# Two matrix products of a gated cross-attention and expert kernel by Strassen's seven products instead of eight, and the loop around them regrouped

**Profile.** The page is one execution under the profiler, slowest core; times in us unless marked ns, Lnnn a source line. Parts: engine busy times, 40 slices in busy tenths (PEclk is TensorE's granted clock), DMA queues, the critical chain, the costliest instruction groups (busy, mean ns, idle before and its releaser), DMA issues.

```text
span 548.5 us, 8009 instructions
## 1 busy us (share of the span) xinstructions
PE 538.9 (98%) x2942; PEld 469.5 (86%) x2942; DVE 329.4 (60%) x883; ACT 167.5 (31%) x308; POOL 102.9 (19%) x64
## 2 busy tenths in 40 slices
PE   8999999999999999999999999899999999999997
PEld 7888888888988897888788899799999999999995
DVE  5979115440457797678777889886654444444443
ACT  6664215111422232223222256323222222222210
POOL 2322440000532151123411118311000000000000
PEclk9999999999999999999999999999999999999999
DMA  5553110950093337533723276133222222222002
GB/s 178 173 206 138 41 39 14 375 230 1 22 346 133 122 134 253 217 115 115 268 115 115 115 277 262 76 116 117 94 89 86 77 76 80 84 92 88 39 38 78
DMA packets 26629, 71.73 MB, mean 131 GB/s; under 512 B 2272, under 2 KB 2400, under 8 KB 26608
## 3 DMA queue, kind: packets, MB, share of 16 engines
q1 hardware_dynamic: 26320, 71.18, 35.5%
q10 hardware_dynamic: 288, 0.27, 0.1%
HBM read 54.67 MB, written 16.78 MB: 130 GB/s over the span
## 4 chain that ended last, share of the span: by engine, by line
PE 86%; DVE 11%; issue 2%; DMA 1%; ACT 1%; DVEq 0%; SPq 0%
PE ps L965 26%; PE ps L1060 17%; PE ps L940 16%; PE ps L1086 15%; PE ps L1010 3%; PE ps L995 3%; PE ps L1039 3%; DVE ct L614 1%; PE ps L1068 1%; DVE x_nat L756 1%; DVE rs L632 1%; DVE rs L636 1%; PE ps L1135 1%; DVE bn L618 1%; DVE bn L619 1%
## 5 line engine op out<-in xcount | busy, mean ns | idle before, releaser
L965 PE MATMUL ps<-ct,mt 128*128 128x512 f32 x768 | 179.8, 392 | 1.7 <-DVE ct L614 1.7
L965 PEld LDWEIGHTS ps<-ct,mt 128*128 128x128 f32 x768 | 143.0, 188 | 33.0 <-DVE ct L614 2.5
L1060 PE MATMUL ps<-art,xnt 128*128 128x288 f32 x768 | 107.1, 297 | 0.0
L1060 PEld LDWEIGHTS ps<-art,xnt 128*128 128x128 f32 x768 | 103.2, 189 | 0.3
L940 PE MATMUL ps<-wq,wk 128*128 128x512 f32 x384 | 87.3, 389 | 0.8 <-ACT wq L448 0.8
L1086 PE MATMUL ps<-bt,zgt 128*128 128x512 f32 x360 | 85.9, 394 | 0.0
L940 PEld LDWEIGHTS ps<-wq,wk 128*128 128x128 f32 x384 | 72.0, 188 | 15.8 <-ACT wk L424 0.9
L1086 PEld LDWEIGHTS ps<-bt,zgt 128*128 128x128 f32 x360 | 66.4, 188 | 13.1
L390 POOL TENSOR_TENSOR cn<-c_nat,cn 128x1024 fp32r<-128x1024 f32 x16 | 38.8, 2425 | 119.7 <-ACT cn L495 119.7
L471 ACT ACTIVATE gbuf<-ps,uk 128x512 f32<-128x512 f32 x32 | 22.0, 688 | 114.3 <-PE ps L965 114.2
L376 POOL TENSOR_TENSOR ct<-ct_raw,ct 128x512 fp32r<-128x512 f32 x20 | 27.8, 1417 | 74.8 <-ACT ct L458 74.8
(11 more groups left out here) (101 smaller groups left out, 532.2 us busy)
## 6 DMA issues: line engine op xcount, KB each, us to landing
ct_raw<-in_ctx_t SPq DMA_DIRECT2D x8, 1024.0 KB, 6.8
c_nat<-in_ctx SPq DMA_DIRECT2D x16, 512.0 KB, 4.5
xt<-in_x_t SPq DMA_DIRECT2D x4, 2048.0 KB, 10.7
x_nat<-in_x SPq DMA_DIRECT2D x16, 512.0 KB, 3.4
x_scratch<-x_nat SPq DMA_DIRECT2D x16, 512.0 KB, 2.6
x<-x_scratch SPq DMA_DIRECT2D x16, 512.0 KB, 3.3
out_x<-x SPq DMA_DIRECT2D x15, 512.0 KB, 2.6
wq_raw<-in_wq SPq DMA_DIRECT2D x16, 256.0 KB, 3.4
```

The costliest lines, as they stand in the source:

```text
L965: last = nc.tensor.matmul(ps[:, i % 2, :], mt[:, a, k, i * P:(i + 1) * P], ct[:, c, k, :], start=(k == 0 and q == 0), stop=(k == KD - 1 an ...
L1060: last = nc.tensor.matmul(ps[:, bank + h, 0:ZC], xnt[:, a, k, :], art[:, c, k, h, :], start=(k == 0 and q == 0), stop=(k == KD - 1 and q = ...
```

**Timings so far.**

| | before |
|---|---|
| time, median of 3 runs | 552.56 us (552.44 to 554.01) |
| span of the profiled execution (its own time was not listed) | 548.5 us |
| TensorE (PE) busy | 538.9 us, 98% |
| weight loads (PEld), beside the matmuls | 469.5 us, 86% |
| VectorE (DVE) busy | 329.4 us, 60% |
| ScalarE (ACT) busy | 167.5 us, 31% |
| GpSimd (POOL) busy | 102.9 us, 19% |
| moved by DMA | 71.73 MB, mean 131 GB/s |
| chain that ended last | PE 86%, DVE 11%, issue 2% |

**Computes.**

```python
def _L0_xattn_ref(text, features, Wq, bq, Wk, bk):
    Q = jnp.einsum('btx,dx->btd', text, Wq) + bq
    K = jnp.einsum('bpx,dx->bpd', features, Wk) + bk
    scores = jnp.einsum('btd,bpd->btp', Q, K) * scale          # scale = 1/sqrt(1024)
    attn = jax.nn.softmax(scores, axis=-1)
    return jnp.einsum('btp,bpd->btd', attn, features)

def _L0_ffn_ref(x, A_w, B_w, Wq_w, keys):                      # 64 experts of rank 8, best 16 taken
    q = jnp.einsum('bsd,rd->bsr', x, Wq_w)
    scores = jnp.einsum('bsr,er->bse', q, keys)
    top_vals, top_idx = jax.lax.top_k(scores, TOP_K)
    top_w = jax.nn.softmax(top_vals, axis=-1)
    gate = jnp.sum(jax.nn.one_hot(top_idx, NUM_EXPERTS) * top_w[..., None], axis=-2)
    z = jnp.einsum('bsd,nd->bsn', x, A_w)                      # n = 512
    z_gated = (z.reshape(..., 64, 8) * gate[..., None]).reshape(..., 512)
    return jnp.einsum('bsn,on->bso', z_gated, B_w) * SCALING

x = x + jnp.tanh(g_xattn[0]) * _L0_xattn_ref(_layernorm(x), ctx_4096, Wq, bq, Wk, bk)
x = x + jnp.tanh(g_ffn[0]) * _L0_ffn_ref(_layernorm(x), A_w, B_w, Wq_w, keys)
```

**Patch.** Each of the two products is cut in halves along all three of its dimensions, and its eight block products are replaced by seven products of sums of blocks (the form of Strassen's method that Winograd gave). For G, the two halves of 1,024 tokens are two "pairs" of seven "slots" each; a slot is one 512x512x512 product of 48 matmuls into four PSUM banks, in four chunks of its contraction. The left operands are sums of blocks of M, made once; the right ones are sums of blocks of ctx^T, made and split for each pair (`t1` to `t4`). The seven results are summed into the four blocks of G, which go to DRAM. G is finished for all 2,048 tokens; the attention of the first pair of tiles stands in its last slots. Then one loop runs over eight pairs of tiles and does, for each, experts_in of the pair, attention of the next and experts_out of the one before as seven products of 6 matmuls; the tanh gate and the normalisation of the gates are folded into z. Mean and variance of the rows go from VectorE to ScalarE.

The core of the diff:

```diff
+            def wait_bank(s, b):
+
+                if s == 0:
+                    pe.wait_ge(mt_raw, 8 + b + 1)
+                elif s == 1:
+                    pe.wait_ge(mt_raw, 12 + b + 1)
+                    pe.wait_ge(uv_set, 2)
+                else:
+                    pr, m = divmod(s - 2, 7)
+                    if s == 12 and b == 0:
+                        pe.wait_ge(pt_lo, 1)
+                    pe.wait_ge((p1_set, e_set, c11_set, u2_set, u4_set, c21_set, c12_set)[m], Q4 * pr + b + 1)
+
+            def slot_chunk(s, k):
+                pr, m = divmod(s, 7)
+                if k == 0:
+                    pe.wait_ge(l_lo, Q4 * m + Q4)
+                pe.wait_ge(ring_lo, 4 * s + k + 1)
+                for b in range(Q4):
+                    if k == 0:
+                        wait_bank(s, b)
                     for q, (a, c) in enumerate(HILO):
-                        last = nc.tensor.matmul(ps[:, i % 2, :], mt[:, a, k, i * P:(i + 1) * P], ct[:, c, k, :],
+                        last = nc.tensor.matmul(ps[:, s % 2 * 4 + b, :], lhs[m][:, a, k, b * P:(b + 1) * P],
+                                                ring[:, k, c, :], start=(k == 0 and q == 0),
+                                                stop=(k == Q4 - 1 and q == 2))
+                    if k == Q4 - 1:
+                        last.then_inc(sl_done, 1)
+                if k < Q4 - 1:
+                    last.then_inc(ck_done, 1)
...
-            def experts_out(s, ks=range(KB), first=False):
+            def out_product(p, m):
+                if p == 0:
+                    pe.wait_ge(bt_lo, m + 1)
+                pe.wait_ge(zc_lo, 4 * p + {P1: 1, P7: 3, P2: 3, P6: 4, P5: 4, P4: 4, P3: 4}[m])
+                b = o_banks(m)
                 for q, (a, c) in enumerate(HILO):
-                    for k in ks:
-                        for h in range(2):
-                            last = nc.tensor.matmul(ps[:, 5 + h, :], zgt[:, a, k, :],
-                                                    bt[:, c, k, h * H2:(h + 1) * H2],
+                    for k in range(2):
+                        last = nc.tensor.matmul(ps[:, b, :], zs[:, Z_OF[m], a, k, :], bt[m][:, c, k, :],
+                                                start=(k == 0 and q == 0),
+                                                stop=(k == 1 and q == 2))
+                last.then_inc(o_done, 1)
+
+            slot_chunk(0, 0)
+            biases()
+            for k in range(1, Q4):
+                slot_chunk(0, k)
+            for s in range(1, NS):
+                for k in range(Q4):
+                    slot_chunk(s, k)
+                    if s == 11 and k == 1:
+                        scores(0)
+                    if s == 11 and k == 2:
+                        transpose_probs(0)
+                    if s == 13 and k == 1:
+
+                        pe.wait_ge(rk_in, 32)
+                        pe.wait_ge(c21_set, Q4 * NPR)
+                        for c in range(KD):
+                            last = nc.tensor.matmul(ps[:, 3, c * NE:(c + 1) * NE], rw[:, c * P:(c + 1) * P], kt[:],
+                                                    start=True, stop=True)
+                        last.then_inc(r_done, 1)
+                        attend(0, 0)
+                    if s == 13 and k == 2:
+                        pe.wait_ge(r_lo, 1)
+                        attend(0, 1)
+
+
+            pe.wait_ge(x1_set, 2)
+            transpose_xn(0, 0)
+            transpose_xn(0, 1)
+
+            for p in range(NPAIR + 1):
+                if p < NPAIR:
+                    if p == 0:
+                        pe.wait_ge(ar_lo, KD)
+                        pe.wait_ge(r_lo, 1)
+                    pe.wait_ge(xnt_lo, 4 * p + 2)
+                    experts_in(p, 0, range(0, 8))
+                if p + 1 < NPAIR:
+                    scores(p + 1)
+                if p < NPAIR:
+                    experts_in(p, 0, range(8, 40))
+                if p + 1 < NPAIR:
+                    transpose_probs(p + 1)
+                if p < NPAIR:
+                    experts_in(p, 0, range(40, 48))
+                if p < NPAIR:
+                    pe.wait_ge(xnt_lo, 4 * p + 4)
+                q = p - 1
+                if p + 1 < NPAIR:
+                    attend(p + 1, 0)
+                    if p >= 1:
+                        pe.wait_ge(zr_set, 2 * q + 2)
+                    if p >= 2:
+                        pe.wait_ge(o21_set, q)
+                    attend(p + 1, 1)
+                if p >= 1:
+                    if p >= 2:
+                        pe.wait_ge(o12_set, q)
+                    out_product(q, P1)
+                if p < NPAIR:
+                    if p + 1 < NPAIR:
+                        pe.wait_ge(x1_set, 2 * (p + 1) + 1)
+                    experts_in(p, 1)
+                if p >= 1:
+                    if p + 1 < NPAIR:
+                        pe.wait_ge(x1_set, 2 * (p + 1) + 2)
+                    elif p >= 2:
+                        pe.wait_ge(zr_set, 2 * q + 2)
+                        pe.wait_ge(o21_set, q)
+                    out_product(q, P7)
+                    out_product(q, P2)
+                    pe.wait_ge(op1_set, q + 1)
+                    out_product(q, P6)
+                if p + 1 < NPAIR:
+                    pe.wait_ge(zg_set, 2 * p + 1)
+                    transpose_xn(p + 1, 0)
+                if p >= 1:
+                    pe.wait_ge(oe_set, q + 1)
+                    out_product(q, P5)
+                    pe.wait_ge(o11_set, q + 1)
+                    out_product(q, P4)
+                if p + 1 < NPAIR:
+                    pe.wait_ge(zg_set, 2 * p + 2)
+                    transpose_xn(p + 1, 1)
+                if p >= 1:
+                    pe.wait_ge(ou2_set, q + 1)
+                    out_product(q, P3)
+                if p < NPAIR:
+                    if p + 1 < NPAIR:
+                        pe.wait_ge(pt_lo, p + 2)
+                    transpose_z(p, 0)
+                    if p >= 1:
+                        pe.wait_ge(oy_set, q + 1)
+                    transpose_z(p, 1)
...
+            def split_right(s, k):
+                dve.wait_ge(ring_hi, 4 * s + k + 1)
+                tt(ring[:, k, 1, :], right_raw(s)[:, k, :], f(ring[:, k, 0, :]), ALU.subtract).then_inc(ring_lo, 1)
+
...
+            def make_t3(pr):
+                for q in (B12, B22):
+                    dve.wait_ge(b_in[q], 16 * (pr + 1))
+                if pr == 0:
+                    dve.wait_ge(btc_st, 16)
+                else:
+                    dve.wait_ge(c21_st, 16 * pr)
+                for r in HALF:
+                    tt(a3[:, r, :], bq[B22][:, r, :], bq[B12][:, r, :], ALU.subtract).then_inc(t3_set, 1)
+
...
+            def take_u2(pr, b):
+                if b == 0:
+                    dve.wait_ge(c11_set, Q4 * pr + Q4)
+                dve.wait_ge(sl_done, Q4 * (7 * pr + P6) + b + 1)
+                tt(a4[:, b, :], bank(pr, P6, b), a4[:, b, :], ALU.add).then_inc(u2_set, 1)
+
+            def take_c22(pr, b):
+                dve.wait_ge(u3_set, Q4 * pr + b + 1)
+                dve.wait_ge(sl_done, Q4 * (7 * pr + P5) + b + 1)
+                nc.vector.scalar_tensor_tensor(a2[:, b, :], bank(pr, P5, b), uk[:, 4 + b:5 + b], a3[:, b, :],
+                                               ALU.add, ALU.add).then_inc(c22_set, 1)
...
+            def c_column(t):
+                dve.wait_ge(c_in, 16 * (t + 1))
+                nc.vector.scalar_tensor_tensor(cbuf[:], cbuf[:], 1.0, v_bc[:], ALU.mult, ALU.mult,
+                                               accum_out=c_cols[:, t:t + 1]).then_inc(c_done, 1)
...
+                    split_right(s, 3)
+                if m == P5:
+                    for b in range(Q4):
+                        take_u2(pr, b)
+                if m == P4:
+                    for b in range(Q4):
+                        take_c22(pr, b)
+                        take_u4(pr, b)
+                if m == P6:
+                    for b in range(Q4):
+                        take_c11(pr, b)
+                if m == P3:
+                    for b in range(Q4):
+                        take_c21(pr, b)
+                if m == P1 and pr > 0:
+                    for b in range(Q4):
+                        take_c12(pr - 1, b)
+                    make_t3(pr)
+                if s == 0:
+                    dve.wait_ge(mt_raw, 16)
+                    tt(lraw[P5][:], lraw[P4][:], q21[:], ALU.add).then_inc(s_raw, 1)
+                if s + 1 < NS:
+                    split_right(s + 1, 0)
+                if m == P7:
+                    make_t2(pr)
+                if m == P2:
+                    make_t1(pr)
+                if m == P6:
+                    make_t4(pr)
+                if s == 0:
+                    dve.wait_ge(s_raw, 2)
+                    tt(lraw[P6][:], lraw[P5][:], q11[:], ALU.subtract).then_inc(s_raw, 1)
...
+            for p in range(NPAIR + 1):
+                if p >= 1:
+
```

(210 more changed lines are left out.)

1450 lines of the change are left out of this document (768 added, 682 removed).

**After the run.** New time over old: 1.1063, so slower.

The kernel after takes 611.8 us (608.6 to 612.66, 5 runs) against 552.83 us: a ratio of 1.1063, 95% interval 1.1031 to 1.1095. It is 59 us slower, where 547 us, 6 us faster, were forecast. Its profiled execution is the fastest of the five, the one of 608.6 us, and spans 606.8 us.

The account below looks back on a forecast made before the run. TensorE was taken to bound the kernel: about 505 us of work plus 38.5 us idle gave a span of 543.5 us, and about 4 us over it the forecast of 547 us, range 535 to 562 us.

Parts of the forecast that it names:

- 12 us of waits in G: While G is made: estimated TensorE waits of 12 us, from VectorE near TensorE's pace and c's columns through one buffer.
- contention of VectorE and GpSimd: First two pairs: splits held at 1.375 us, sums at 2.7 us, kernel takes 562 us; slower overall was given 0.26.
- The end: After the last transpose: four GpSimd sums and the splits precede the last products, about 10.5 us of TensorE idle time.
- The hand-over from G to the loop, with the first pair: Between G and loop: first tile's addition, squares and normalisation leave about 5 us open; each loop pair adds 1 us.
- TensorE's work: Whole kernel: seven products for eight remove 34 us of TensorE work, leaving about 505 us.
- The count: Large matmuls in G and experts_out: 96 of 768 and 48 of 384 removed.
- the price at the full clock: Per matmul: 0.234 us in G, 0.239 us in experts_out; a 48-matmul slot of G lasts 11.2 us.
- The steady pair of the loop: In the loop: about 32 us of matmuls a pair, with 1 us of waits allowed, 8 us in all.
- VectorE's load in a slot: First pair of G: splits, sums and evictions or columns need 9 to 11 us of VectorE, near TensorE's pace.
- the saving: G and experts_out: removed matmuls save 22.5 us and 11.5 us of TensorE, 34 us together.

**Why the prediction was wrong.**

**The main cause.** The kernel went from 552.8 to 611.8 us because two streams of small side work, whose loads pass through one buffer each, stand in the queues of the engines that feed TensorE while G is made. ScalarE's statistics of x stand ahead of its copies of the next operands. VectorE's columns of c (one number for each token of ctx that is added to the scores) stand ahead of its splits and its sums of G. TensorE is busy 11.5 us less than before, but its idle time rose from 9.6 to 79.4 us. With the loads of x dropped, ScalarE's work on them kept, the time fell by 26 us (583.1 us on a chip where, by the ratio of 1.1063, the kernel after would take 609.3); with the loads of ctx for the columns dropped, by 14 us; with both dropped, and at the end of the kernel the additions for the last two pairs moved from GpSimd to VectorE, by 48.5 us to 560.8 us. In that last run eleven and a half of the fourteen slots of G (its block products) ran back to back, TensorE busy 129.3 of 130.5 us.

**How the wait arises.** A slot of G is 11.2 us of matmuls. In it ScalarE has two tiles of x to take, each a load of 3.2 to 7.2 us and then 2.65 us of work (147.93 to 150.58 us) before the buffer is free for the next: two such rounds are longer than the slot. Six slots in a row took 91.0 us for 67 us of matmuls. For c, slots 9 and 10 ask three rounds each of 3.1 to 4.9 us of load and 1.2 us of work, and the two slots up to the first scores took 39.1 us for 22.5 us of matmuls. Loads issued earlier did little: with the first load of x in each slot put ahead of the stores in the transfer queue the time fell by 4 us. The Trainium skill, "Perfetto Trace Analysis", section "Tensor Engine Instruction (MATMUL, LD_WEIGHTS)", says that ScalarE, VectorE and GpSimd are strictly first in, first out; the trace agrees, since ScalarE stood idle 8.29 us before a tile of x while the copies that TensorE needed stood behind it. The Trainium skill, "Trainium Kernel Development and Optimization", section "Best Practices", advises double buffers to overlap transfers with compute. The runs with the loads dropped show what waiting for them cost; no run shows how much of it a second buffer would give back.

**The step that failed first: 12 us of waits in G.** They were 38.1 us. The forecast weighed VectorE's splits, sums and columns against the time of a slot, and named the one buffer of c without working out its rounds. It left out ScalarE, and with it the statistics of x, whose loads cost the most. ScalarE's share of busy time (31% before, 46% after) gave no warning: what counted was what stands in its queue ahead of the work that TensorE needs, and how long that waits.

**The rival that was named, contention of VectorE and GpSimd, was not the cause.** The forecast gave 562 us for it, with splits at 1.375 us. That was a mean from the trace before: three splits there took 2.57 us together with GpSimd busy for a third of that time, three others 5.12 us with GpSimd busy for nine tenths of it. In the kernel after they took 0.96 us on average against 0.69 us from PSUM, and one took 1.78 us at 118.2 us, with GpSimd busy from 115.7 to 122.4 us, and others 0.69 us between 206 and 262 us, with GpSimd idle. The Trainium skill, "SBUF — State Buffer", section "Who interferes with whom", has this rule: a VectorE operation with two SBUF inputs contends with a GpSimd one that reads SBUF; the durations agree. But with the loads dropped the splits took 0.99 us and the slots still ran at TensorE's pace.

**The end: 10.5 us of idle time forecast, 20.2 us measured (from 552 us on).** The sum had the round through the sums of z, but not GpSimd's order: the six additions for one pair, 7.5 us, stand ahead of the sums of z for the next, and in the last pair they stand alone at the end. With the additions of the last two pairs on VectorE, TensorE's last wait fell from 9.3 to 5.5 us and the end from 30.1 to 21.7 us in the trace. The time fell by only 4 us; the traced execution had lost as much before the end, for a reason that no run shows.

**The hand-over from G to the loop, with the first pair: 6 us forecast, 13.5 us idle measured,** and more on the clock. The first wait, for the normalisation of the first tile, was 4.1 us where 5 us were forecast. The sum lacked what follows it: ScalarE normalises both tiles of a pair through one buffer, and TensorE waited 2.1 us for the second tile of the first pair and 3.95 us for that of the second. No run took this apart.

**TensorE's work: 505 us forecast, 527.4 us measured.** The count was right, 672 matmuls for 768 and 336 for 384, and so was the price at the full clock: a slot of 48 took 11.2 us as forecast, and six matmuls of experts_out took 1.36 us from their start to the start of the next group (399.04 to 400.40 us), 0.227 us each, where 24 of them took 5.54 us before, 0.231 us each. What the sum lacked is a term for the clock. The mean granted clock was 1.00 before and 0.951 after; over 606.8 us that is, as an estimate, 30 us of full speed not granted, in part while TensorE stood idle. The matmuls of G took 164.2 us in the kernel after and 154.5 us in the one without the loads; the granted clock was 0.92, 0.86 and 0.93 in the stretches with waits, that is, part of the time at 1.2 GHz, and 1.00 without them. After waits of 5.77, 3.43 and 3.29 us the next 48 matmuls took 12.6 to 12.8 us, after waits of 1.0 to 1.8 us they took 11.2 us. At the end the clock was 0.50, that is 1.2 GHz, from 581 to 587 us, a stretch in which TensorE came out of 9.3 us of doing nothing, and 0.65 in the next 6 us. So a long wait was paid twice, as idle time and in slower matmuls behind it.

**What was right.** The steady pair of the loop: 32 us of matmuls and 1 us of waits were forecast, and the trace has 33.0 us with 32.05 us busy. VectorE's load in a slot, forecast at 9 to 11 us, was 9.2 us in the run without the loads (105.9 us for eleven and a half slots). And the saving is real: without the waits G's matmuls took 154.5 us for 179.8 us. The rest of the change uses it up: even with the loads dropped and the end mended the kernel takes 560.8 us against 550.7 us, with 38 us of TensorE idle where the kernel before had 9.6.

**What to carry to other kernels.**

When a change cuts the work of the bounding engine, list for every engine that feeds it what stands in its queue between two deliveries, with the load each item waits for, and compare the sum of those rounds, load and work through one buffer, with the time of one slot. A side task with a single buffer must not stand in the queue of an engine that delivers operands; give it a second buffer, or a stage in which that engine has nothing urgent (neither was run here). At the end of a loop, check what each in-order queue still holds for the pair before.

**What the runs showed of the hardware.**

A VectorE subtraction of 128x512 in SBUF took from 0.69 to 1.78 us, the longest while GpSimd worked beside it, and a mean of 0.99 us, with VectorE busy 81% of the time, did not hold TensorE up. The granted clock was 1.00 in the steady pairs, where TensorE had only gaps near 1 us in 33 us, and 0.62 from 262 to 273 us, the stretch in which the wait of 10.4 us ended. Matmuls of 128x512 that follow one another took 0.23 us each at the full clock, in groups of 6 as in groups of 24 or 48; a time per matmul taken from a group's busy time counts the overlapping end of each group in, and reads higher for short groups (0.249 us for those of 6 to 18, 0.239 us for those of 24 before).
